# Splitting the attention-output tile into two interleaved halves, and running the weight-quantization jobs whole, wider and one per tile

**Profiler page.** How to read it: one execution, slowest core, us unless ns; L and a number is a source line. 1 busy time by engine, 2 the same in 40 slices (tenths; PEclk the granted TensorE clock), 3 DMA queues, 4 the chain that set the end, 5 groups by cost and what they waited for, 6 DMA issues and landing times.

```text
span 3927.4 us, 28159 instructions; the slowest of 8 cores (3884.1 to 3927.4 us)
## 1 busy us (share of the span) xinstructions
PE 1620.5 (41%) x7488; PEld 714.6 (18%) x7488; DVE 2275.4 (58%) x3697; ACT 761.6 (19%) x1139; POOL 621.5 (16%) x453
## 2 busy tenths in 40 slices
PE   0644555579941221211006545552442442341069
PEld 0322222234420000000002212221211111110024
DVE  2888888872344566666224666720667667667301
ACT  0433333343320101010002121210221221221000
POOL 0222222210000111011002222200221221221000
PEclk9877777798875565655558767775766766775579
DMA  4222222221113111110351211128000000000562
GB/s 161 73 70 70 64 63 73 70 76 49 54 40 95 40 46 48 48 43 30 111 127 50 68 58 63 58 61 139 8 15 13 10 15 15 8 15 15 104 149 103
DMA packets 220805, 237.30 MB, mean 60 GB/s; under 512 B 173284, under 2 KB 173284, under 8 KB 219622
## 3 DMA queue, kind: packets, MB, share of 16 engines
q1 hardware_dynamic: 194502, 151.07, 14.7%
q0 software_dynamic: 14624, 51.92, 4.3%
q10 hardware_dynamic: 11520, 32.51, 2.1%
HBM read 127.46 MB, written 66.58 MB: 49 GB/s over the span
## 4 chain that ended last, share of the span: by engine, by line
DVE 46%; PE 25%; issue 10%; DMA 9%; ACT 4%; SPq 4%; DVEq 1%; POOL 1%; ACTq 0%; POOLq 0%
PE KV L930 4%; DVE q_m L376 4%; DVE q_lt L373 3%; DMA wldB<-conv_wT 3%; DVE q_amax L330 3%; DVE q_a L360 2%; DVE q_m L394 2%; DVE q_m L388 2%; DVE q_m L400 2%; DVE q_m L382 2%; PE PA L1025 2%; DVE q_g L409 2%; DVE q_m L406 2%; DVE q_lt L385 2%; DVE q_m L391 2%
## 5 line engine op out<-in xcount | busy, mean ns | idle before, releaser
L355 POOL TENSOR_TENSOR q_ss<-q_sgn,q_hs 128x1024 f32<-128x1024 f32 x132 | 249.2, 1888 | 1747.2 <-DVE q_hs L346 1086.0
L1025 PE MATMUL PA<-wgT,xqTall 128*128 128x512 bf16 x384 | 114.3, 448 | 636.6 <-ACT hsila L1039 524.8
L360 DVE TENSOR_TENSOR q_a<-q_a,q_inv 128x1024 f32<-128x1024 f32 (+1 forms) x48 | 92.7, 1932 | 201.3 <-ACT q_a L326 195.6
L576 PE MATMUL PA<-wTs,xTa 128*128 128x512 bf16 x256 | 121.4, 474 | 190.8 <-ACT xTa L571 178.2
L576 PE MATMUL PA<-wTs,xTb 128*128 128x512 bf16 x256 | 124.5, 486 | 169.0 <-ACT xTb L571 151.7
L360 POOL TENSOR_TENSOR q_a<-q_a,q_inv 128x1024 f32<-128x1024 f32 (+1 forms) x84 | 184.2, 2193 | 0.0
L1025 PEld LDWEIGHTS PA<-wgT,xqTall 128*128 128x128 bf16 x384 | 41.0, 109 | 698.1 <-issue 670.1
L376 DVE TENSOR_SCALAR q_m<-q_a 128x1024 bf16<-128x1024 f32 x132 | 161.0, 1220 | 0.0
L373 DVE TENSOR_SCALAR q_lt<-q_a 128x1024 bf16<-128x1024 f32 x132 | 148.1, 1122 | 22.0 <-POOL q_a L360 22.0
L326 ACT ACTIVATE q_a<-wqld 128x1024 f32<-128x1024 f32 (+1 forms) x68 | 70.1, 1031 | 393.3 <-DVE q_m L400 351.3
L1103 PE MATMUL PA<-wdT,hqTall 128*128 128x512 bf16 x176 | 71.2, 405 | 173.1 <-DMA hqTall<-hqspill 173.1
(11 more groups left out here) (242 smaller groups left out, 4631.6 us busy)
## 6 DMA issues: line engine op xcount, KB each, us to landing
xb<-x_all SPq DMA_DIRECT2D x64, 512.0 KB, 4.3
wldB<-conv_wT SPq DMA_DIRECT2D x32, 512.0 KB, 3.6
wld<-qkv_wT SPq DMA_DIRECT2D x8, 1536.0 KB, 6.8
wqld<-w_gate POOLq DMA_DIRECT2D x22, 512.0 KB, 4.7
wqld<-w_up POOLq DMA_DIRECT2D x22, 512.0 KB, 4.6
hqspill<-hq ACTq DMA_DIRECT2D x16, 704.0 KB, 3.1
wqld<-w_down POOLq DMA_DIRECT2D x16, 512.0 KB, 4.4
wgq<-wqout POOLq DMA_DIRECT2D x22, 256.0 KB, 2.5
```

The lines of the kernel that those rows point to most:

```text
L355: oprw(p, 'gpsimd', lambda g, NB=NB, W=W, sgn=sgn, hs=hs, ssb=ssb: g.tensor_tensor(ssb.ap[:, 0:W].rearrange("p (a b) -> p a b", b=QB), sgn ...
L360: oprw(p, u_eng, lambda g, NB=NB, W=W, inv=inv, qa=qa: g.tensor_tensor(qa.ap[:, 0:W].rearrange("p (a b) -> p a b", b=QB), qa.ap[:, 0:W].re ...
L576: oprw(p, 'tensor', lambda T, kc=kc, hh=hh, xT=xT: T.matmul((PA if hh == 0 else PB).ap[:], xT.ap[:, kc * 128:(kc + 1) * 128], wTsC[kc].ap[ ...
L1025: oprw(p, 'tensor', lambda T, kc=kc, occ=occ, w=w, pg=pg, t=t: T.matmul(pg.ap[:, 0:w], xqTallC[kc].ap[:, kc * S_core + t * 128:kc * S_core ...
```

**Starting point.**

| what | value |
|---|---|
| time, median of 2 runs | 3904.81 us (3902.15 to 3907.46) |
| the profiled execution: its time, and the span of its slowest core | 3928.98 us, 3927.4 us |
| busy share of the span: VectorE, TensorE, ScalarE, GpSimd | 58%, 41%, 19%, 16% |
| stage B, 1210 to 1860 us: VectorE, TensorE busy | 406.14 us, 128.26 us |
| between, 1860 to 2055 us (weights loaded for B2): VectorE busy | 43.85 us |
| B2 while it has jobs, 2055 to 2518 us: VectorE, TensorE busy | 291.49 us, 241.22 us |
| B2 to its end, 2518 to 2642 us: VectorE, TensorE busy | 51.52 us, 80.01 us |
| GpSimd product q_ss, 128x1024, mean | 1888 ns |
| load of a 128x1024 weight block, issue to landing | 4.6 us |
| first and last transposes of outz in B begin | 1219.5 us, 1832.8 us |
| one main part in B, 128x1024, first to last instruction | 1506.98 to 1517.27 us |
| B2's last job store is issued | 2636.2 us |

**Task.**

```python
def fp4_quant_dequant(x):                    # blocks of 16 along the last dim
    scale = jnp.maximum(jnp.max(jnp.abs(xb), -1, keepdims=True) / 6.0, 1e-12)
    idx = jnp.searchsorted(_MID, jnp.abs(xb / scale))
    return _GRID[idx] * jnp.sign(xb) * scale

xn = _layernorm(x)
# attention, 16 heads of 64: q, k = phi(q), phi(k)
kv = einsum('bhnd,bhne->bhde', k, v)
out = einsum('bhnd,bhde,bhn->bhne', q, kv, z)
x1 = xn + gamma * (out @ proj_w.T + proj_b)
hdd = gelu(_rmsnorm(x1) @ conv1_w.T + conv1_b)
attn = x1 + gamma * (hdd @ conv2_w.T + conv2_b)
# feed-forward: w_gate, w_up (2816 x 1024), w_down (1024 x 2816), all quantized
h = silu(q(xn) @ q(w_gate).T) * (q(xn) @ q(w_up).T)
return x + attn + q(h) @ q(w_down).T
```

**Modification.** Stage B's tile is cut in two where the projection ends. `stageBb(t)` keeps the part up to the projection, `stageBb2(t)` has the rest (x1, its norm, the quantization of xn), and is called one tile later. The weight jobs of `w_down` become two of 1408 columns in place of 1024, 1024 and 768, so 60 jobs in place of 68; a job wider than 1024 runs its first 1024 columns and then the remaining 384 through a first and a main part of their own. Stage B takes jobs up to number 40 (two) instead of 43 (five). In B2 one whole job follows each tile, and those left over run after the loop.

```diff
-    WJW = 1024
+    WJW = 1408
...
-        wjobs.append((d_wd, d_wdq, r, 0, 1024))
-        wjobs.append((d_wd, d_wdq, r, 1024, 1024))
-        wjobs.append((d_wd, d_wdq, r, 2048, IFF - 2048))
+        wjobs.append((d_wd, d_wdq, r, 0, WJW))
+        wjobs.append((d_wd, d_wdq, r, WJW, WJW))
...
+    def stageBb2(t):
+        pr = t % 2
...
+        prA, prB = (PA, PB) if t % 2 == 0 else (PC, PD)
         for hh, pbk in ((0, prA), (1, prB)):
             oprw(p, 'vector', lambda v, hh=hh, pbk=pbk, x1=x1, xn=xn: v.tensor_tensor(
...
     stageBa(0)
     for t in range(T_own):
+        stageBb(t)
+        if t > 0:
+            stageBb2(t - 1)
         if t + 1 < T_own:
             stageBa(t + 1)
-        stageBb(t)
-        if t % 3 == 2 and wj_i < min(len(wjobs), 43):
+        if t % 3 == 2 and wj_i < min(len(wjobs), 40):
             emit_wjob(wj_i, QSET1)
             wj_i += 1
+    stageBb2(T_own - 1)
...
     for t in range(T_own):
         stageB2m(t)
         if t > 0:
             stageB2c(t - 1)
         if t + 1 < T_own:
             stageB2oai(t + 1)
-        for _r in range(2):
-            if wm < wp - 1:
-                emit_wjob_main(wm)
-                wm += 1
-            if wl < len(wjobs):
-                emit_wjob_load(wl)
-                wl += 1
-            if wp < wl - 1:
-                emit_wjob_prerest(wp)
-                wp += 1
+        if wj_i < len(wjobs):
+            emit_wjob(wj_i)
+            wj_i += 1
     stageB2c(T_own - 1)
...
+    while wj_i < len(wjobs):
+        emit_wjob(wj_i)
+        wj_i += 1
```

More of the change, by code:

```diff
@@ L790, in stageBb @@
                 reads=[ones1, gpb], writes=[pbk])
+    def stageBb2(t):
+        pr = t % 2
+        x = xbB[pr]
+        xn = xnBP[pr]
+        x1 = x1P[pr]
+        oacc = oaP[pr]
+        xn2 = xn2P[pr]
+        mv = mvP[pr]
+        prA, prB = (PA, PB) if t % 2 == 0 else (PC, PD)
         for hh, pbk in ((0, prA), (1, prB)):
@@ L947, in build_nc @@
     stageB2oai(0)
-    wl = wp = wm = wj_i
     for t in range(T_own):
@@ L954, in build_nc @@
             stageB2oai(t + 1)
-        for _r in range(2):
-            if wm < wp - 1:
-                emit_wjob_main(wm)
-                wm += 1
-            if wl < len(wjobs):
-                emit_wjob_load(wl)
-                wl += 1
-            if wp < wl - 1:
-                emit_wjob_prerest(wp)
-                wp += 1
-    stageB2c(T_own - 1)
[L967 to L985, removed]
+        if wj_i < len(wjobs):
+            emit_wjob(wj_i)
+            wj_i += 1
+    stageB2c(T_own - 1)
+    while wj_i < len(wjobs):
+        emit_wjob(wj_i)
+        wj_i += 1
     p.barrier()
```

**After the run.** New time over old: 0.9637, so faster.

The changed kernel takes 0.9637 of the time before, 95% interval 0.9589 to 0.9684. On the 3904.81 us of before that is 3763 us, 142 us less. Over all runs of this comparison the medians are 3800.35 us and 3924.15 us; they hold runs in which one die ran at a lower clock, which the ratio leaves out. The two profiled executions took 3765.53 us and 3928.98 us.

A forecast was written before the change was run, and what follows sets the result against it. VectorE, executing in order, was taken to set the pace of stage B and of B2's tiles with jobs. From 3905 us, B's 170 us off and B2's 25 us on gave 3760, kept as 3765 us, range 3725 to 3815.

The forecast's parts named there:

- the first term: Stage B: the split lets VectorE finish the tile before during the projection wait, about -100 us, some 10 more at the second half.
- which wait stays: Stage B: of VectorE's waits for the projection, 104.1 us over 16 tiles, all but the last were to go.
- The second step: Stage B: three of five jobs leave, each having cost 21 us, for -63 us.
- The third step: B2: tiles with 1408-column jobs take about 32 us and four jobs are left over; some 25 us longer, perhaps 60.
- the Gelu behind the job's second Abs: B2: Abs of the 384 columns waits inside the main part, the next Gelu behind it; a tile takes about 32 us.
- The 23 us of the first four tiles: B2: the first four tiles keep 23 us each, while twelve take 32.
- The other side of the forecast: Held Gelu stretches twelve B2 tiles to 41 us (+108 us), B's adds lose the 110 us; near 3975 us; slower 0.02.

**Why the prediction was right.**

The forecast was 3765 us with a range of 3725 to 3815 us; the ratio puts the kernel at 3763 us. The sum held, and its terms held in unequal measure: stage B lost 180.3 us where 170 were forecast, B2 gained 50.1 where 25 were, and the stages that the change does not touch differed by 3.4. That the errors partly cancel, and the sum comes within 2 us, is luck; the direction and the size rest on the first term.

The main cause of the gain is that VectorE no longer stands still for the projection in stage B. In every tile of the kernel before it waited about 6.5 us for the first half and 0.9 us for the second, 117.5 us in all on one core. With the tile cut in two and nothing else changed, the kernel took 0.9724 of the time, those waits were gone, and stage B took 117.5 us less. The prediction had 110 us for this and was right in mechanism and size. It was wrong about which wait stays: it said the last tile's. The last tile has the half of the tile before it to cover its projection, and waits no more; in its place VectorE waits 8.1 us once in the second tile, where it reaches the heads' output before TensorE is through with the first projection.

The second step was that three jobs leave B for 21 us each, 63 us together. B lost 180.3 us in all, so 62.8 us beyond the split; with the job changes alone it lost 72.0 us. The size held within what two executions differ by.

The third step was that B2 gets some 25 us longer, perhaps 60. It got 50.1 us longer. This is the term that was too small, and it erred in two places. The twelve tiles of the loop with 1408-column jobs were put at 32 us and took 33.1 (eleven of them lie between the loads issued at 1983.28 and 2346.92 us), about 13 us more together; the four jobs left after the loop were put at 124 us and took 134 (from the last add at 2347.4 us to the last store at 2481.0 us); at the forecast's own 33 us each they make 132, so most of this second error is in its sum. The work itself was sized well: the first 1024 columns took 17.2 us (forecast 17.5) and the whole job 26.2 (forecast 26). What was not counted in the loop is the load: it is issued behind the store of the job before, and so behind that job's main part, and VectorE waited 29.9 us for it in the loop and 22.1 us behind it. With the next load issued ahead of the main part, those waits vanished, B2 fell from 713.3 to 641.2 us, and the kernel came to 0.9511 of the time before. The prediction named the Gelu behind the job's second Abs as what sets the pace of these tiles. The trace has that order (Abs waits inside the main part, and Gelu starts when it has run), and with the load out of the way such a tile took 30.7 us, so this step was near; in the changed kernel the load came last and made it 33.1. The 23 us of the first four tiles came true with that unpriced load in them: with the load ahead they took 20.

The job changes taken alone, without the split, gave 0.9954 with an interval that includes 1; its four lowest times were some 20 us under the lowest of the kernel before. Three jobs fewer in B won 72 us on one core, and B2, with the three jobs more and each load behind the store of the job before, gave 41 us of it back. Most of the gain of this change, and all of it that the intervals tell from noise, is the split.

The other side of the forecast, 3975 us, needed a projection still unfinished when VectorE comes to the deferred adds, and 41 us per tile in B2. Neither happened: x1's waits for the projection went to zero, since in a jobless tile VectorE works 26 us between a tile's outz and its adds, and transposes and projection took about 10 us of that. The held-back Gelu did stretch the tiles with wide jobs, but to 33 us, not 41.

Whether a deferred half tile is needed was tested as well: with the 10.3 us of quantization of the tile before moved between outz and the adds, in the one-piece tile, the kernel took 0.9692 of the time. The gain belongs to the covered wait, whatever covers it.

**What to carry to other kernels.**

Where the busiest engine executes in order and waits in each tile for a chain on other engines, look for work of its own that is ready at that point and longer than the wait, and put it between the request and the use; moving 14 instructions did as much as restructuring the tile. A load that is issued by an in-order engine behind a store starts only when the store's data are ready, so here the second load buffer was of no use until the load was issued ahead of that store; moving it took 72 us off B2. And a move of work from one stage to another is to be priced on both sides: here three jobs fewer saved 72 us in B when nothing was changed there but their number, and B2 took back 41 us of that.

**What the runs showed of the hardware.**

Two VectorE instructions that read a float32 tile of 128x1024 in SBUF took over three times as long while GpSimd's two products ran. In the kernel before, q_lt took 2.31 us and the following q_m 2.42 us while GpSimd was at them, and the next instruction of the same shape 0.68 us:

```profile
2295.18 2.31 DVE L373 TENSOR_SCALAR q_lt<-q_a 128x1024 bf16<-128x1024 f32 x1
2297.41 2.42 DVE L376 TENSOR_SCALAR q_m<-q_a 128x1024 bf16<-128x1024 f32 x1
2299.75 0.68 DVE L379 TENSOR_SCALAR q_m<-q_a 128x1024 bf16<-128x1024 f32 x1
```

```profile
2295.01 1.92 POOL L355 TENSOR_TENSOR q_ss<-q_sgn,q_hs 128x1024 f32<-128x1024 f32 x1 [1.12 <-DVE q_hs L346]
2296.91 2.37 POOL L360 TENSOR_TENSOR q_a<-q_a,q_inv 128x1024 f32<-128x1024 f32 x1
```

That is 3.35 us more than two undisturbed ones, close to the 3.62 us that VectorE waits for the same products when the job runs whole. So taking the stagger away cost VectorE only 0.4 us per 1024 columns (17.2 against 16.8 us): it turned a slow overlap into a wait of nearly the same length. The Trainium skill, page "SBUF — State Buffer", section "SBUF: two separate sides", says that VectorE and GpSimd share a pair of SBUF ports, and that a GpSimd instruction and a VectorE instruction of certain kinds (in a mode that uses two ports, or with two inputs in SBUF) lock each other out of it for the whole instruction, so that the one that comes second waits. The trace agrees in kind: each of the two stretched instructions began after a product had begun and ended 0.55 us after that product did, close to its own undisturbed length of 0.68 us; the third is back at 0.68 us. Which of its modes VectorE ran in, no trace here shows.

The same order of start decides the 1.6 us per tile by which moving 14 instructions did better in stage B than the deferred half. With the deferred half (read in the changed kernel), VectorE's instruction that makes xn began 0.17 us after GpSimd's product (1394.76 against 1394.59 us) and took 2.31 us. With the 14 instructions moved, it began 0.26 us ahead of the product and took 0.72 us, and the product took 2.24 us in place of 1.93:

```profile
1437.05 0.72 DVE L734 TENSOR_SCALAR xnBa<-xbBa,stats 128x1024 f32<-128x1024 f32 x1
```

```profile
1437.31 2.24 POOL L355 TENSOR_TENSOR q_ss<-q_sgn,q_hs 128x1024 f32<-128x1024 f32 x1 [20.75 <-DVE q_inv L349]
```
